# Moving a layernorm from ahead of the first gather loop into its first iterations, in a graph layer and routed FFN kernel

## What was changed

There is no pass over x ahead of the loop. The source list is loaded, transposed and staged first, and the gathers of the first 7.5 iterations (halves 0 to 14) read x itself. DVE takes statistics of the gathered rows and ScalarE (ACT) normalises them in place; TensorE waits for that. In each of halves 0 to 13 one of 14 chunks of 896 rows of x is also loaded, normalised and stored to the scratch, by DVE and ACT, with DMAs issued by ACT. The gathers of half 15 wait for the last of these stores. The block schedule of layer one is capped: up to half 12 no block falls due, and from then on the cap rises by two a half until it meets the old schedule, which is at most half + 3. Both halves of aggT are cleared by ACT, one of them before the tables are copied.

```diff
-    LNC = NB // T
-    LNI = LNC // SLOTS
-    LNB = 4
-    LTAIL = NB - LNC * T
+    LNT = 7
+    LNR = LNT * P
+    LNC = NB // LNT
+    RAWI = LNC // 2
+    LNSHORT = LNC * LNR - N
...
+        xc = [work[:, at:at + LNT * C].rearrange("p (t c) -> p t c", t=LNT) for at in (0, 2 * HID + C)]
+        assert LNT * C <= 2 * HID and 2 * HID + C + LNT * C <= 16 * C
...
-        def half_flags(eng, h):
-
-            v = eng.value_load(regs[0:1, bass.ds(h, 1), 0], min_val=0, max_val=(1 << 17) - 1)
+        def half_flags(eng, layer, h):
+
+            v = eng.value_load(regs[0:1, bass.ds(h, 1), 0 if layer else 3], min_val=0, max_val=(1 << 17) - 1)
...
-
+            tables = ((rsrc_i, src, s_rows[0]), (rdst_i, dst, s_rows[1]), (rwgt, edge_weight, s_rows[2]))
+
+            def body(to, frm, done):
+                sp.dma_start(to[:, 0:GCH - 1, :],
+                             frm[0:BODY * GE].rearrange("(c p e) -> p c e", p=P, e=GE)).then_inc(done, 16)
...
-                sp.dma_start(to[:, 0:GCH - 1, :],
-                             frm[0:BODY * GE].rearrange("(c p e) -> p c e", p=P, e=GE)).then_inc(s_rows, 16)
-                sp.dma_start(to[0:FULL_ROWS - BODY, GCH - 1, :],
-                             frm[BODY * GE:FULL_ROWS * GE].rearrange("(p e) -> p e", e=GE)).then_inc(s_rows, 16)
-                sp.dma_start(to[FULL_ROWS - BODY:FULL_ROWS - BODY + 1, GCH - 1, 0:LAST_EDGES],
-                             frm[FULL_ROWS * GE:E].rearrange("(a e) -> a e", a=1)).then_inc(s_rows, 16)
-            for c in range(4, XAHEAD):
-                sp.dma_start(rows[:, c, :, :], x_chunk(c)).then_inc(s_xin[c], 16)
-            for i in runs(sp, LNI):
-                for s in range(SLOTS):
-                    c = SLOTS * i + s
-
-                    to = (s + XAHEAD) % SLOTS
-                    if not isinstance(i, int) or c + XAHEAD <= LNC:
-                        need(sp, s_xst[to], 16 * (i + 1 if s >= 2 else i))
-                        if isinstance(i, int) and c + XAHEAD == LNC:
-
-                            sp.dma_start(rows[:, to, 0, :], x[LNC * T * P:(NB - 1) * P, :]).then_inc(s_xin[to], 16)
-                            sp.dma_start(rows[0:LAST, to, 1, :], x[(NB - 1) * P:N, :]).then_inc(s_xin[to], 16)
-                        else:
-                            sp.dma_start(rows[:, to, :, :], x_chunk(c + XAHEAD)).then_inc(s_xin[to], 16)
-                    sp.wait_ge(s_nd, c + 1)
-                    sp.wait_ge(s_na, c + 1)
-                    sp.wait_ge(s_np, c + 1)
-                    sp.dma_start(xn_chunk(c), rows[:, s, :, :]).then_inc(s_xst[s], 16)
-            sp.wait_ge(s_nd, LNC + 1)
-            sp.wait_ge(s_na, LNC + 1)
-            sp.dma_start(xn_d[LNC * T * P:(NB - 1) * P, :], rows[:, 0, 0, :]).then_inc(s_xst[0], 16)
-            sp.dma_start(xn_d[(NB - 1) * P:N, :], rows[0:LAST, 0, 1, :]).then_inc(s_xst[0], 16)
+            tail(*tables[0])
+            tail(*tables[1])
+            body(*tables[2])
+            tail(*tables[2])
 
...
-            for layer, source in ((0, xn_d), (1, h1_d)):
-
-                if layer == 0:
-                    pool.wait_ge(s_xst[0], 16 * (LNI + 2))
-                    for s in range(1, SLOTS):
-                        pool.wait_ge(s_xst[s], 16 * LNI)
-                else:
-                    pool.wait_ge(s_h1st, 16 * NB)
-                def iteration(i, par):
-                    for s in range(SLOTS):
-                        g = SLOTS * i + s
-                        if s % HALF == 0:
-                            hold(pool, s_idx[layer], 2 * i + s // HALF + 1)
-                        hold(pool, s_mm[layer], g + 1)
-                        for t in range(T):
-                            at = idx[:, 2 * par + s // HALF, s % HALF, t:t + 1]
-                            pool.indirect_dma_start(rows[:, s, t, :], None, source,
-                                                    bass.IndirectOffsetOnAxis(at, 0))\
-                                .then_inc(s_gath[layer][s], 16)
-
-                with pool.Fori(0, ITERS // 2) as q:
-                    for par in range(2):
-                        iteration(2 * q + par, par)
-                iteration(ITERS - 1, (ITERS - 1) % 2)
+            def gathers(layer, source, i, par, half):
+                for u in range(HALF):
+                    s = half * HALF + u
+                    if u == 0:
+                        hold(pool, s_idx[layer], 2 * i + half + 1)
+                    hold(pool, s_mm[layer], SLOTS * i + s + 1)
+                    for t in range(T):
+                        at = idx[:, 2 * par + half, u, t:t + 1]
+                        pool.indirect_dma_start(rows[:, s, t, :], None, source,
+                                                bass.IndirectOffsetOnAxis(at, 0))\
+                            .then_inc(s_gath[layer][s], 16)
+
+            def iteration(layer, source, i, par):
+                for half in range(2):
+                    gathers(layer, source, i, par, half)
+
+
+            with pool.Fori(0, RAWI // 2) as q:
+                for par in range(2):
+                    iteration(0, x, 2 * q + par, par)
+            iteration(0, x, RAWI - 1, (RAWI - 1) % 2)
+            gathers(0, x, RAWI, RAWI % 2, 0)
+            pool.wait_ge(s_xst, 16 * LNC + 1)
+            gathers(0, xn_d, RAWI, RAWI % 2, 1)
+            with pool.Fori((RAWI + 1) // 2, ITERS // 2) as q:
+                for par in range(2):
+                    iteration(0, xn_d, 2 * q + par, par)
+            iteration(0, xn_d, ITERS - 1, (ITERS - 1) % 2)
+
+            pool.wait_ge(s_h1st, 16 * NB)
+            with pool.Fori(0, ITERS // 2) as q:
+                for par in range(2):
+                    iteration(1, h1_d, 2 * q + par, par)
+            iteration(1, h1_d, ITERS - 1, (ITERS - 1) % 2)
 
...
+            act.wait_ge(s_const, 2)
+            act.activation(aggT[:, 1, :], zeros[:, 0, 0:1].to_broadcast([P, AGG]), ACT.Copy).then_inc(s_aggclear, 1)
+            for n in range(3 * GCH):
+                copy_table(n)
             act.wait_ge(s_const, NCONST)
             act.wait_ge(s_grow, 1)
-            act.activation(aggT[:, 1, :], zeros[:, 0, 0:1].to_broadcast([P, AGG]), ACT.Copy).then_inc(s_aggclear, 1)
+            act.wait_ge(s_tcopied, 3 * GCH)
+            act.activation(aggT[:, 0, :], zeros[:, 0, 0:1].to_broadcast([P, AGG]), ACT.Copy).then_inc(s_aggclear, 1)
             act.wait_ge(s_regs, 1)
...
+            def chunk_rows(c):
+
+                at = c * LNR - ((c + 3) >> 4) * LNSHORT - ((c + 2) >> 4) * LNR
+                return bass.ds(at if isinstance(c, int) else nc.s_assert_within(
+                    at, 0, N - LNR, skip_runtime_bounds_check_because="the last chunk ends at the last row"), LNR)
+
+            def load_chunk(c, buf):
+                act.dma_start(xc[buf], x[chunk_rows(c), :].rearrange("(p t) f -> p t f", t=LNT)).then_inc(s_xin, 16)
+
+            def row_root(pair, s):
+                act.wait_ge(s_var, pair + 1)
+                act.activation(std[:, s:s + 2, :], mv[:, s:s + 2, :, 1], ACT.Sqrt, bias=epsc[:, :]).then_inc(s_std, 1)
+
+            def row_normalise(pair, s):
+                act.wait_ge(s_nmr, pair + 1)
+                for n in range(2):
+                    for t in range(T):
+                        last = act.activation(rows[:, s + n, t, :], rows[:, s + n, t, :], ACT.Identity,
+                                              bias=nmr[:, s + n, t:t + 1], scale=rstd[:, s + n, t:t + 1])
+                    last.then_inc(s_na, 1)
+
+            def chunk_root(c):
+                act.wait_ge(s_xvar, c + 1)
+                act.activation(xstd[:, :], xmv[:, :, 1], ACT.Sqrt, bias=epsc[:, :]).then_inc(s_xstd, 1)
+
+            def chunk_normalise(c, buf):
+                act.wait_ge(s_xnmr, c + 1)
+                for t in range(LNT):
+                    last = act.activation(xc[buf][:, t, :], xc[buf][:, t, :], ACT.Identity,
+                                          bias=xnmr[:, t:t + 1], scale=xrstd[:, t:t + 1])
+                last.then_inc(s_xna, 1)
+
+            def chunk_store(c, buf):
+                hold(act, s_xna, c + 1)
+                hold(act, s_xst, 16 * c + 1)
+                act.dma_start(xn_d[chunk_rows(c), :].rearrange("(p t) f -> p t f", t=LNT), xc[buf])\
+                   .then_inc(s_xst, 16)
+
+            load_chunk(0, 0)
+            act.sem_inc(s_xst, 1)
+            for pair in range(HALF // 2):
+                row_root(pair, 2 * pair)
+            for pair in range(HALF // 2):
+                row_normalise(pair, 2 * pair)
+            with act.Fori(0, RAWI) as i:
+                for half in range(2):
+                    h = 2 * i + half
+                    _, start, end = half_flags(act, 0, h)
+                    ticks(act, start, end, lambda j: tick1(j, h))
+                    ahead = (1 - half) * HALF
+                    row_root(2 * h + 2, ahead)
+                    row_normalise(2 * h + 2, ahead)
+                    chunk_root(h)
```

(230 more changed lines are left out.)

136 lines of the change are left out of this document (48 added, 88 removed).

## The computation

```python
# x (12500, 256) f32; src, dst (200000,) int32, dst ascending; edge_weight (200000,)
def _layernorm(x, axis=-1, eps=1e-05):
    m = jnp.mean(x, axis=axis, keepdims=True)
    v = jnp.var(x, axis=axis, keepdims=True)
    return (x - m) / jnp.sqrt(v + eps)

def _gcn_layer(x, W, b, edge_weight, edge_src, edge_dst):
    support = x @ W
    msgs = support[edge_src] * edge_weight[:, None]
    agg = jax.ops.segment_sum(msgs, edge_dst, num_segments=N_NODES)
    return agg + b

# _L0_gnn_ref
h = jax.nn.elu(_gcn_layer(x, W1, b1, edge_weight, edge_src, edge_dst))
h = jax.nn.elu(_gcn_layer(h, W2, b2, edge_weight, edge_src, edge_dst))
...
x = x + _L0_gnn_ref(_layernorm(x, axis=-1), ...)
x = x + _L0_ffn_ref(_layernorm(x, axis=-1)[None], ...)[0]   # 8 experts, each row goes to one
```

## Where the time went without the edit

| | |
|---|---|
| measured, median of 3 (lowest to highest) | 4645.29 us (4645.1 to 4646.57) |
| the profiled execution | 4646.0 us, span 4644.1 us |
| busy over the span | PE 77%, POOL 69%, DVE 42%, ACT 23% |
| chain that ended last | POOL rows L542 58%, issue 19%, PE 15%, DMA 4% |
| gather issues, each layer | 1568, 949 and 952 ns mean |
| window 0 to 50 us | DVE 41.0, ACT 18.0, POOL 21.7 us busy, DMA 92%, 323 GB/s |
| window 600 to 1100 us (layer one) | PE 354.0, POOL 378.4, DVE 163.4, ACT 38.9 us busy, DMA 39%, 112 GB/s |

### One profiled run, no edit

One profiled execution on the slowest core, in us unless ns is written; L12 is line 12 of the kernel. 1 busy time (PEld: TensorE's weight loads), 2 busy tenths in 40 slices (PEclk: granted clock), 3 DMA queues, 4 the chain that ended last, 5 costly groups with the idle time before them and its releaser, 6 DMA issues.

```text
span 4644.1 us, 84335 instructions
## 1 busy us (share of the span) xinstructions
PE 3564.0 (77%) x21450; PEld 3342.0 (72%) x21451; DVE 1951.5 (42%) x6618; ACT 1053.6 (23%) x1720; POOL 3226.8 (69%) x3389
## 2 busy tenths in 40 slices
PE   2777766777776777768878788888888788769998
PEld 1666666666666666658878778888778778758887
DVE  8433333333333333324544454444544454463333
ACT  4100000000000000004333333333333333341111
POOL 5777777777777777767777777777777777604444
PEclk7666666666666666658888888888888888889999
DMA  8333333333333333334444444444444444335554
GB/s 281 114 112 111 113 113 112 113 111 112 113 112 111 113 112 112 113 94 122 148 146 143 146 142 146 144 146 146 141 146 144 146 142 146 120 128 174 179 179 149
DMA packets 248131, 626.46 MB, mean 135 GB/s; under 512 B 63397, under 2 KB 110458, under 8 KB 247490
## 3 DMA queue, kind: packets, MB, share of 16 engines
q0 software_dynamic: 170688, 492.87, 37.0%
q1 hardware_dynamic: 76930, 129.30, 7.8%
HBM read 519.25 MB, written 103.63 MB: 134 GB/s over the span
## 4 chain that ended last, share of the span: by engine, by line
POOL 58%; issue 19%; PE 15%; DMA 4%; DVE 2%; POOLq 1%; ACT 1%; DVEq 0%; SPq 0%; ACTq 0%
POOL rows L542 58%; PE pA L1325 8%; PE pA L1193 3%; DMA rows<-xn_scratch,idx 1%; DMA rows<-h_scratch,idx 1%; PE pC L1315 1%; PE pB L1315 1%; PE pB L1234 1%; POOLq L328 1%; PE pT L1303 1%; PE pC L1216 0%; DMA xn_scratch<-rows 0%; DMA aggT<-pay_scratch,ids 0%; DVE stats L754 0%; DMA rows<-in_x_dram 0%
## 5 line engine op out<-in xcount | busy, mean ns | idle before, releaser
L1193 PE MATMUL pA<-S,rows 128*128 128x96 f32 x12544 | 2131.5, 343 | 960.1 <-DMA rows<-xn_scratch,idx 525.2
L1193 PEld LDWEIGHTS pA<-S,rows 128*128 128x128 f32 x12544 | 2012.5, 253 | 1089.0 <-DMA rows<-xn_scratch,idx 401.4
L542 POOL DMA_INDIRECT rows<-h_scratch,idx x1568 | 1492.3, 952 | 496.3 <-issue 488.7
L542 POOL DMA_INDIRECT rows<-xn_scratch,idx x1568 | 1488.2, 949 | 483.0 <-issue 478.4
L866 DVE TENSOR_SCALAR S<-iota_p,tdst,twgt 128x96 f32<-128x96 f32 x3168 | 874.1, 350 | 9.1 <-issue 9.0
L915 DVE TENSOR_TENSOR aggT<-aggT,pA 128x192 f32 x784 | 274.2, 350 | 1251.2 <-PE pA L1193 1118.2
L924 DVE TENSOR_TENSOR zb<-pZ,brow 128x256 f32<-128x256 f32 x198 | 84.0, 424 | 855.5 <-issue 624.2
L625 ACT ACTIVATE stage<-aggT 128x256 f32 x196 | 81.7, 417 | 1390.4 <-DVE aggT L915 1372.4
L1234 PE MATMUL pB<-work,w 128*128 128x128 f32 x3232 | 386.5, 278 | 0.0
L1325 PE MATMUL pA<-aggT,work 128*128 x1680 | 381.7, 381 | 0.0
L1234 PEld LDWEIGHTS pB<-work,w 128*128 128x128 f32 x3232 | 370.1, 192 | 0.0
(11 more groups left out here) (178 smaller groups left out, 2224.3 us busy)
## 6 DMA issues: line engine op xcount, KB each, us to landing
pay_scratch<-work SPq DMA_DIRECT2D x98, 512.0 KB
rows<-xn_scratch,idx POOLq DMA_INDIRECT x1568, 2.8
rows<-h_scratch,idx POOLq DMA_INDIRECT x1568
h_scratch<-work SPq DMA_DIRECT2D x98, 128.0 KB
pay_scratch<-work SPq DMA_DIRECT2D x98, 128.0 KB
work<-in_x_dram SPq DMA_DIRECT2D x97, 128.0 KB
rows<-in_x_dram SPq DMA_DIRECT2D x24, 512.0 KB, 5.8
xn_scratch<-rows SPq DMA_DIRECT2D x24, 512.0 KB, 6.0
```

Source lines behind the costliest of these rows:

```text
L542: pool.indirect_dma_start(rows[:, s, t, :], None, source, bass.IndirectOffsetOnAxis(at, 0))\
L1193: last = mm(to[:, k * W:(k + 1) * W], rows[:, slot, t, k * P:(k + 1) * P], Sx[:, t, :], start=(t == 0), stop=(t == T - 1))
```

## Timing with the edit

The edit cost 0.83% of the run time.

The changed kernel takes 4685.35 us (median of 8, 4682.24 to 4687.66) beside 4646.94 us for the kernel before in the same runs (median of 8, one of which took 6161.1 us and hardly moves it): a ratio of 1.0083, 95% interval 1.0072 to 1.0094. It is 38 us slower. The forecast was 26 us faster.

What follows compares the result with a forecast made beforehand. The prediction took layer one as bound by GpSimd's gather issue, 20 us a half. 68 us won by the sooner first gather, less 14, 3, 22 and 3, gave 26 us won: 4619 us, range 4596 to 4650.

Steps and rivals of the forecast that it cites:

- First gather at about 20 us, 68 us won: Start of layer one: the first gather needs only the transposed source list, so starts at 20 us instead of 88.15.
- 14 us lost at the start: Start of layer one: eight buffers last to 60 us, but the first product is done near 74; 14 us lost.
- 3 us lost in the raw halves: Halves reading x itself: DVE comes to 17 of 20 us, so GpSimd mostly keeps its pace; 3 us allowed.
- the strongest way to the other side: DVE's serial half takes 23 us, not 20, and catching up costs 1.5 a half: 57 us more lost; slower 0.09.
- 22 us at the last store: After half 14, GpSimd waits for the last chunk's store, behind statistics and normalisations of half 14's rows: 22 us lost.
- 3 us for catching up on blocks: Later halves, two blocks each: PE's half lengthens from 14 towards 19 us, its DVE and ACT chain more; 3 us lost.
- contention: Raw halves, rival from the follow-ups: the copy's traffic or ScalarE's DMA issues slow the gathers, halves staying above 23 us.

## Afterwards

### Why the prediction was wrong

**Main cause.** The changed kernel is 38 us slower because the raw halves, in which gathered rows and a chunk of x are both normalised, take about 26 us where GpSimd's gather issue takes 20, and because GpSimd, which has run ahead of DVE, then stands until the last chunk is stored. The first gather did start 70.0 us sooner (18.16 us beside 88.15), but the first 240 gathers lasted 62.7 us longer (362.3 beside 299.6) and GpSimd then stood 47.5 us. With the copy of x left out the kernel took 4581.1 us, with the rows' normalisation left out 4576.4: either one alone fits into GpSimd's 20 us, both together on DVE and ScalarE, in this order and with DVE's loop, do not.

**First gather at about 20 us, 68 us won: right.** It started at 18.16 us. The reading that layer one is bound by gather issue, so that a sooner start counts in full, was right too: with either half of the new work left out the kernel came out 65 and 69 us faster than before.

**14 us lost at the start, because the first product would be late: too much.** The first product came at 56.6 us, not at 70, and GpSimd waited 2.4 us once. DVE had done the tables and register values by 42.3 us.

**3 us lost in the raw halves, since DVE would be busy 17 of 20 us and GpSimd would mostly keep its pace: this is the step that failed.** It cost about 60 us: the first 240 gathers took 62.7 us more, and 2.4 of these are the wait at the first product. The prediction summed DVE's busy time and took that as fitting. The busy time was about right (146.8 us in 240, or 16.0 in a half of 26.1 us), but DVE works through its instructions one after another and needs more than their busy time. In the changed kernel it also waited 4.1 us a half for the chunk's load, ScalarE and TensorE, and stood idle for 5.4 us a half with nothing in the profile that it waited for. These are two limits, one behind the other, and the runs part them:

- About 2.5 us a half is the order. The load of the next chunk is issued only when this chunk is normalised and its store issued, takes 6.9 us, and DVE asks for that chunk ahead of the second pair of rows; so load, two sets of statistics, adds, scales and two normalisations are one chain of 26.1 us. With the loads issued early by SyncE, or with the chunk's statistics moved behind the rows, the kernel took 4648.1 and 4648.0 us: 37 us back either way. The same instructions in another order ran faster, so the amount of work was not the limit.
- About 3 us a half, once that chain was broken, is DVE's time between instructions. With the chunk's statistics moved, DVE had 15.6 us of work in 23.7 us and waited for other engines only 1.2 us; most of the rest was gaps of 5.4 to 5.8 us at each edge of its loop, 1.3 us between halves and up to 2 us ahead of the adds. With the loop written out on DVE alone, on top of that order, the kernel took 4607.0 us (38 us less, each beside the kernel before of its own rounds), with 21.7 us of such gaps in 240 us instead of 59.5. Gaps on ScalarE, 3.7 us and a table load of 1.28 us in every half, were nearly as large; taking them out of the same order, with DVE's loop left in, gained nothing (4648.5 us).

The gaps stood in the trace of before as well, where DVE had two thirds of its time to spare:

```profile
303.70 0.42 DVE L924 TENSOR_TENSOR zb<-pZ,brow 128x256 f32<-128x256 f32 x1 [5.33 <-issue]
```

That DVE's serial order costs 23 us a half stood in the prediction as the strongest way to the other side, at 4676 us and with a chance of slower of 0.09. It had the right engine and the serial order, but it counted only waits for ScalarE and TensorE, and neither the load nor DVE's own gaps; the chance was far too small. That its time was near (4685 measured) is in part luck, as its parts were off both ways: 26 us a half instead of 23, a stop of 47 us instead of 22, 2.4 us at the start instead of 14, and nothing for catching up on blocks where it had 21.

**22 us at the last store: 47 were measured.** The links were as listed, but the prediction let DVE and ScalarE be abreast of the gathers when GpSimd arrives. When they set the pace GpSimd runs ahead as far as its eight buffers, two halves, let it, and at half 15 it waits for that lag. When it had issued the last gather of half 14, at 381.4 us, DVE was still in half 12, which it ended at 392.0; it ended half 13 at 417.0, and the last store was issued at 424.5. The stop shrank with the pace: 47.5 us at 26 us a half, 41.1 at 23.7, 28.9 at 20.5 (where DVE was only one half behind), and 4.2 where only the copy is done.

**3 us for catching up on blocks: it cost nothing.** From the 241st gather to the first of layer two the kernel before takes 1683.7 us and the changed one 1681.6.

**Rival that fell: contention.** With the copy alone the DMA engines moved 196 GB/s from 100 to 340 us, more than the changed kernel's 152, and GpSimd kept 1.25 us a gather.

The Trainium skill, page "Perfetto Trace Analysis", section "Identifying the Most-Contended Engine", names occupancy as the way to find the bottleneck, and calls it for Vector, Scalar and GpSimd also a fair measure of how close they are to the roofline. By that rule alone DVE and GpSimd are tied at 66% in the kernel with the chunk's statistics moved, each with a third of its time free; yet writing out DVE's loop gained 38 us. The measurement decides: the gaps that nothing in the profile ends have to be added to the busy time.

What is left open: what the gap at the loop's edge is made of. Writing the loop out also turns values that were computed in registers into constants, so branch, register work and the fetching of instructions are not parted by these runs. Nor was the loop written out in the changed kernel's own order, where the chain through the load may hide the gap. The Trainium skill, page "Runtime: NRT & Kernel Launch", section "Instruction fetch mechanics", says that a taken branch to a target outside the fetched window stalls until the page is fetched, while straight-line code is prefetched. The traces agree with it in kind (5.4 to 5.8 us at the edge with the loop, 0.7 to 1.0 us where the code runs straight on); no run here shows the fetch itself.

### What to carry to other kernels

Work that is moved under a bound by issue fits only if the whole serial stream of each engine that takes it fits, and that is busy time plus the gaps for which the profile prints "issue", at loop edges above all; here they could be seen in the trace of before, on the engine that was idle enough to hide them. Follow also one item of the new work once around the loop, from a load's issue to the next load's: a load issued behind the use of the previous item can put its whole latency into the period, here 6.9 of 26.1 us. And a producer that runs N buffers ahead pays for that lead where it must at last wait for the consumer's end, here 47.5 us.

### What the runs showed of the hardware that was not expected

- DVE stands idle 5.4 to 6.0 us at the edge of the raw loop, whose body is two halves, and 1.1 to 1.3 us between the two halves, with nothing in the profile that it waits for; written out, 0.7 to 1.0 us at either place.
- In the raw loop with its block branch ScalarE loads a table (1.28 us) in every half from 100 to 340 us, although no block falls due there; with branch and bounds left out there is none in that stretch. The Trainium skill, page "ScalarE: Activation LUTs", section "What ACT_TABLE_LOAD costs", gives about 1283 ns for the load itself; the trace agrees (mean 1283 ns).
- GpSimd's indirect gather issue keeps its 0.95 us and, where it waits for no product, 0.30 us between two, in windows with DMA traffic from 106 to 196 GB/s.
